# Graph attention on one core: the dense parts of the last chunk but one moved into the last eight edge groups

### What is the reference?

```python
h = relu(layernorm(x))                      # 3125 nodes, 128 features
for l in range(2):                          # two layers
    xn = layernorm(x); xp = xn + xn @ Wpos + bpos + deg * Wdeg
    q, k, v = xp @ Wq + bq, xp @ Wk + bk, xp @ Wv + bv      # 8 heads of 16
    att = clip(sum(q[dst] * k[src]) / 4, -50, 50)           # 103125 edges, sorted by dst
    aggr = segment_softmax_sum(att, v[src], dst)            # onto the nodes
    x = x + aggr @ Wo + bo
    x = x + gelu(layernorm(x) @ W1 + b1) @ W2 + b2          # 512 hidden
out = x_in + x
```

### What does the change do?

The slot tables of chunk 7 now say also where in a slot a part stands: ahead of the group's work (PRE), in its midst (MID), or behind it (POST). All its parts down to the projection of queries, keys and values stand in slots -8 to -3 relative to chunk 8's start, which are slots 195 to 200. Only its self-loop scores and values, the copy of its queries and their exponential stay behind the last group. Before, output transposes and the output projection stood in slots 196 and 197, the second layer norm and the hidden layer in slots 197 to 201, and all later parts behind the last group.

```diff
-LATE_DVE = {DVE_LN2: -5, DVE_Y: 1, DVE_LN1: 5, DVE_QKV: 12, DVE_SCORES: 13, DVE_LOOP: 15}
-LATE_PE = {PE_LN2: -4, PE_FF: -3, PE_FF + 1: -2, PE_Y: -1, PE_LN1: 5, PE_QKV: 9}
-LATE_ACT = {ACT_STD2: -6, ACT_LN2: -4, ACT_FF: -3, ACT_FF + 1: -2, ACT_STD1: 2, ACT_LN1: 5, ACT_Q: 13, ACT_LOOP: 14}
-LATE_SP = {SP_OUT: 6, SP_TABLE: 13}
+PRE, MID, POST = range(3)
+LATE_DVE = {DVE_NORM: (-8, POST), DVE_O: (-7, MID), DVE_LN2: (-7, POST), DVE_Y: (-4, MID), DVE_LN1: (-4, POST), DVE_QKV: (-3, MID),
+            DVE_SCORES: (13, POST), DVE_LOOP: (15, POST)}
+LATE_PE = {PE_OUT: (-8, POST), PE_O: (-7, PRE), PE_LN2: (-7, POST), PE_FF: (-6, PRE), PE_FF + 1: (-6, POST), PE_Y: (-5, POST),
+           PE_LN1: (-4, POST), PE_QKV: (-3, PRE)}
+LATE_ACT = {ACT_OUT: (-8, POST), ACT_STD2: (-7, PRE), ACT_LN2: (-7, MID), ACT_FF: (-6, MID), ACT_FF + 1: (-6, POST), ACT_STD1: (-4, PRE),
+            ACT_LN1: (-4, MID), ACT_Q: (13, POST), ACT_LOOP: (14, POST)}
+LATE_SP = {SP_OUT: (-3, POST), SP_TABLE: (-3, POST)}
...
-def parts_at(s, late):
+def parts_at(s, late, where=POST):
 
     for c in range(NCH) if s < GROUPS else reversed(range(NCH)):
         at = s - BASE[c]
-        if c == LATE:
-            moved = [part for part, slot in late.items() if BASE[-1] + slot == s]
-            at = moved[0] if moved else -1 if at in late else at
-        yield c, at
+        moved = [part for part, place in late.items() if c == LATE and place == (s - BASE[-1], where)]
+        for part in moved:
+            yield c, part
+        if where == POST and not moved:
+            yield c, -1 if c == LATE and at in late else at
...
                 for s in range(SLOTS):                    # TensorE
                     n = l * GROUPS + s
+                    dense_parts(l + 1, s, PRE)
                     if s + 1 < GROUPS:
                         edge_q(n + 1)
...
                 for s in range(SLOTS):                    # ScalarE
                     n = l * GROUPS + s
+                    dense_parts(l + 1, s, PRE)
                     if s < GROUPS:
                         edge_exp(n)
+                    dense_parts(l + 1, s, MID)
+                    if s < GROUPS:
                         if s + 2 < GROUPS:
                             edge_spread(n + 2)
                     dense_parts(l + 1, s)
...
                 add(1)                                    # VectorE, within edge_iteration
+                dense_parts(n // GROUPS + 1, g, MID)
                 edge_att(n)
                 add(2)
```

More of the change, by code:

```diff
@@ L1041, in ff_out, with dense_parts @@
                     mm.then_inc(full(phase, c, "y")[0], 1)
-            def dense_parts(phase, s):
-                for c, at in parts_at(s, LATE_PE):
+            def dense_parts(phase, s, where=POST):
+                for c, at in parts_at(s, LATE_PE, where):
                     nb = CHUNKS[c][1]
@@ L1241, in gelu, with dense_parts @@
                 act.activation(hT[:, f, 0:nb * P], bank_cols(phase, c, f"f{f}"), ACT.Gelu, bias=w[l][:, V_FF + f:V_FF + f + 1]).then_inc(read(phase, c, f"f{f}")[0], 1)
-            def dense_parts(phase, s):
-                for c, at in parts_at(s, LATE_ACT):
+            def dense_parts(phase, s, where=POST):
+                for c, at in parts_at(s, LATE_ACT, where):
                     b0, by = CHUNKS[c][0], blocks_by(c)
@@ L1625, in loop1_values, with dense_parts @@
                                   loops[:, b0:b0 + nb, D:AGG].unsqueeze(3).broadcast_to([P, nb, H, HD]), ALU.mult).then_inc(s_loop1, 1)
-            def dense_parts(phase, s):
-                for c, at in parts_at(s, LATE_DVE):
+            def dense_parts(phase, s, where=POST):
+                for c, at in parts_at(s, LATE_DVE, where):
                     nb = CHUNKS[c][1]
```

### What does the profiler show before the change?

One profiled execution on the slowest core, in us unless ns is written; L12 is line 12 of the kernel. 1 busy time (PEld: TensorE's weight loads), 2 busy tenths in 40 slices (PEclk: granted clock), 3 DMA queues, 4 the chain that ended last, 5 costly groups with the idle time before them and its releaser, 6 DMA issues.

```text
span 2186.1 us, 32409 instructions
## 1 busy us (share of the span) xinstructions
PE 1440.6 (66%) x8227; PEld 1259.2 (58%) x8227; DVE 1714.3 (78%) x5103; ACT 940.3 (43%) x2179; POOL 1567.6 (72%) x1669
## 2 busy tenths in 40 slices
PE   4876575666667566667676656566666667566676
PEld 3665565555556555556556555555555556565565
DVE  8759888888878878887867777787777778777776
ACT  8324343533535353534454334343343535344344
POOL 6177777777777777777727777777777777777773
PEclk8869888877978787877878677877797877778777
DMA  2365445444444444444424444444444444444442
GB/s 87 110 178 173 142 148 155 137 146 133 143 132 127 142 134 133 135 141 135 132 70 140 126 135 134 138 126 139 133 136 128 138 135 128 135 135 138 124 139 58
DMA packets 123504, 289.29 MB, mean 132 GB/s; under 512 B 31524, under 2 KB 57056, under 8 KB 123328
## 3 DMA queue, kind: packets, MB, share of 16 engines
q0 software_dynamic: 77824, 212.31, 33.6%
q1 hardware_dynamic: 45504, 74.92, 10.4%
HBM read 275.44 MB, written 8.38 MB: 130 GB/s over the span
## 4 chain that ended last, share of the span: by engine, by line
POOL 46%; issue 21%; DVE 12%; PE 10%; DMA 6%; ACT 4%; SPq 1%; DVEq 1%; ACTq 0%
POOL kvr L804 46%; DMA kvr<-kv_table,srcidx 5%; DVE agg L1709 3%; PE bank L1082 3%; PE bank L1095 2%; DVE kvr L1325 2%; DVE prod L1678 1%; DVE msg L1700 1%; PE bank L819 1%; PE bank L1018 1%; ACT apart L1282 1%; ACT onehotT L1286 1%; DVE onehot L1670 1%; PE bank L913 1%; SPq L663 1%
## 5 line engine op out<-in xcount | busy, mean ns | idle before, releaser
L804 POOL DMA_INDIRECT kvr<-kv_table,srcidx x1612 | 1528.0, 948 | 553.3 <-issue 480.1
L1082 PE MATMUL bank<-q,onehotT 128*128 x3320 | 624.6, 347 | 692.5 <-DVE prod L1678 462.1
L1082 PEld LDWEIGHTS bank<-q,onehotT 128*128 128x128 f32 x3320 | 532.7, 244 | 804.5 <-issue 803.6
L1095 PE MATMUL bank<-msg,onehot 128*128 128x136 f32 x3320 | 614.3, 345 | 4.0 <-DVE msg L1700 3.8
L1095 PEld LDWEIGHTS bank<-msg,onehot 128*128 128x128 f32 x3320 | 575.9, 253 | 5.9 <-DVE msg L1700 5.8
L1292 ACT ACTIVATE bank<-attc 128x32 f32<-128x32 f32 x404 | 81.2, 201 | 1144.0 <-DVE attc L1694 1143.4
L1709 DVE TENSOR_TENSOR agg<-agg,bank 128x136 f32 x1624 | 472.9, 291 | 49.0 <-PE bank L1095 42.8
L1678 DVE TENSOR_TENSOR prod<-kvr,bank 128x512 f32<-128x512 f32 x404 | 276.6, 685 | 294.6 <-DMA kvr<-kv_table,srcidx 254.8
L1282 ACT ACTIVATE apart<-relT,minus_p 128x512 bf16<-128x512 bf16 x416 | 293.7, 706 | 2.7 <-DMA relT<-rel_table 2.3
L1670 DVE TENSOR_TENSOR onehot<-bank,rel 128x512 f32<-128x512 f32 x416 | 283.1, 683 | 0.2
L1700 DVE TENSOR_TENSOR msg<-kvr,bank 128x512 f32<-128x512 f32 x404 | 274.6, 680 | 6.3 <-ACT bank L1292 6.2
(11 more groups left out here) (217 smaller groups left out, 848.6 us busy)
## 6 DMA issues: line engine op xcount, KB each, us to landing
relT<-rel_table SPq DMA_DIRECT2D x104, 512.0 KB, 4.2
kvr<-kv_table,srcidx POOLq DMA_INDIRECT x1612
loop_kv<-kv_table SPq DMA_DIRECT2D x25, 128.0 KB
kv_table<-qkv SPq DMA_DIRECT2D x25, 128.0 KB, 3.3
kv_table<-onehot SPq DMA_DIRECT2D x8, 256.0 KB, 2.2
w<-weights SPq DMA_DIRECT2D x2, 840.0 KB, 7.8
loops<-x_in SPq DMA_DIRECT2D x5, 320.0 KB, 5.4
q<-qkv SPq DMA_DIRECT2D x25, 64.0 KB
```

The lines of the kernel that those rows point to most:

```text
L804: pool.indirect_dma_start(kvr[:, n % RING, j, :], None, kv_table[l], bass.IndirectOffsetOnAxis(ap=srcidx[:, step:step + 1], axis=0)).then_ ...
L1082: mm = pe.matmul(bank[2][:, j * D:(j + 1) * D], onehotT[:, m % OHT, j, :], q[:, bass.ds(ranks[j + h], 1), :].rearrange("p a c -> p (a c)") ...
L1095: mm = pe.matmul(sum_ps(n, k), onehot[:, m % OH, j, :], msg[:, n % 2, j, :], start=(m, j) == of[0], stop=(m, j) == of[-1])
```

### How fast was the old version?

| | before |
|---|---|
| time, median of 3 runs (lowest, highest) | 2185.23 us (2182.8, 2187.89) |
| the profiled execution: its own time, its span | 2187.86 us, 2186.1 us |
| POOL (GpSimd) busy | 1567.6 us, 72% |
| DVE (VectorE) busy | 1714.3 us, 78% |
| PE (TensorE matmul) busy | 1440.6 us, 66% |
| ACT (ScalarE) busy | 940.3 us, 43% |
| chain that ended last, by engine | POOL 46%; issue 21%; DVE 12%; PE 10%; DMA 6%; ACT 4% |
| mean granted TensorE clock | 0.799 |

### Faster or slower?

The kernel needs nearly the same time, 0.40% more.

The kernel with the change takes 2196.86 us (median), the kernel before, beside it, 2186.24 us. The ratio is 1.0040, with a 95% interval of 1.0029 to 1.0051: slower by about 8.8 us. The ratio is that of the means over fast executions, 2195.65 and 2186.89 us; one of the changed kernel's eleven, at 2286.93 us, was in the slow state and counts in its median only. Run once more in another session the ratio was 1.0032 (1.0020 to 1.0045), about 7 us. The profiled execution took 2194.50 us, its span is 2192.4 us, against 2187.86 and 2186.1 before.

A forecast was written before the change was run, and what follows sets the result against it. GpSimd's gathers, one group in about 5 us, were taken to pace most of a layer. Behind the last gather, 2.3 + 1.2 + 0.7 - 1.5 = 2.7 us a layer, 5.4 in all, gave 2179.8 us, range 2175.5 to 2185.5.

The forecast's parts named there:

- Only the stretch behind a layer's last gather can change: Gathers on GpSimd set the pace over most of a layer; the change acts only between the last gather and what follows.
- The wait for the output projection: Last groups of a layer: VectorE's 1.94 us idle for chunk 7's output projection shrinks, gaining at most 2.3 us a layer.
- The exponential of the last group no longer waits behind chunk 7's activations: ScalarE, last group: chunk 7's hidden activations and table loads no longer precede the last exponential, gaining 1.2 us a layer.
- About 5 us of TensorE's work and 3 us of VectorE's enter slots with 1 to 2 us to spare: Slots of the last groups: chunk 7's work moved into them costs about 1.5 us a layer.
- Chunk 7's parts stand among chunk 8's: Behind the last group: chunk 7's normalisation and second matmul no longer stand among chunk 8's parts, gaining about 0.7 us a layer.
- The way to the other side: Inside the groups, cross-engine waits end the last groups some 3 us later a layer, about 2188 us; slower by over 0.2%: 0.10.

### Why was the prediction wrong?

The forecast was 2179.8 us, 5.4 us faster; it is 7 to 9 us slower. The main cause: in layer one the second matmul, the layer norm one and the projection of chunk 7, the last but one of the chunks of nodes, now run inside the last groups of edges, where they delay the last group's product by 3.6 us against the last gather (11.4 us in place of 7.8), while behind the groups TensorE, with that work gone, idles longer (8.2 and 8.3 us, 5.5 before) and is granted less of its clock (0.57 and 0.68 in two profiles, 0.84 before), so that the stretch from chunk 8's norm to the first gather of layer two grows from 21.1 us to 24.4 and 22.6, though work has left it. With layer norm one, projection and the stores of the table rows put back behind the last group the kernel took 1.0002 times the time before (0.9993 to 1.0012), against 1.0040 and 1.0032 with the change.

Point by point:

- *Only the stretch behind a layer's last gather can change.* Right for the most part, with a rest. With the change in layer two alone the time is 0.9994 of before, so the loss comes with layer one; 5.8 and 4.2 us of it lie behind its last gather in the two profiles, and some 2 us are not placed (below).
- *The wait for the output projection, 1.94 us, shrinks when the part stands in the midst of a slot, worth at most 2.3 us a layer.* Right: it was 0.23 us, and in layer one the product of group 198 starts 7.3 and 7.6 us ahead of the last gather where it started 4.8 us ahead. The gain, 2.6 and 2.8 us, was real and gone two groups later. (The bound of 2.3 was itself 0.2 too high: the last gather's start, 1112.7, and the 5.72 us that one took to land make 1118.4, not 1118.2.)
- *The exponential of the last group no longer waits behind chunk 7's activations, worth 1.2 us a layer.* Right: VectorE's wait fell from 1.42 to 0.25 us in both layers, and in layer one last product to norm went from 7.5 to 6.5 and 6.6 us. In layer two the same stretch went from 7.2 to 6.1 us in one profile and was 7.1 in the other.
- *About 5 us of TensorE's work and 3 us of VectorE's enter slots with 1 to 2 us to spare, charged at 1.5 us a layer.* This is the main step that failed, and it failed in layer one. It added up work; but the parts are a chain across three engines, and every engine runs its program in order. Second matmul, addition and statistics, normalisation, transposes, copy and projection, one behind the other, reach from 1112.47 to 1122.62 us on the chain of waits, and the last group's queries stand behind them. The products of the last three groups are 7.70 and 5.69 us apart, 3.55 and 4.01 before. From the product of group 198 to that of 201 it took 18.7 and 19.0 us where it had taken 12.6: the term was 6.1 to 6.5 us, not 1.5. With layer norm one and the projection back behind the groups that stretch took 14.15 us, and in layer two, where neither exists, 14.1 and 13.9 where it had taken 12.9, so 1.5 us was about right for the other parts, as far as single profiles tell (the kernel with the change in layer two alone had 11.6 us in layer one where the kernel before had 12.6); layer norm one and the projection are what it missed.
- *Chunk 7's parts stand among chunk 8's, worth 0.7 us a layer.* Wrong in sign, in layer one above all. VectorE ran 12 instructions fewer there, but the parts had been filling TensorE's gaps: its projection ran between chunk 8's second matmul and chunk 8's projection, which took 0.70 us a block before and up to 1.22 us after. Added up over the chain of waits from the norm to the first gather, TensorE's steps, all of them chunk 8's, took 10.3 us before and 13.9 and 12.0 after, everything else 10.7 and 10.5: the stretch grew by TensorE's matmuls alone. The forecast left the clock out altogether. That the clock sets this stretch is shown by the changed kernel with useless matmuls added in its gaps: 19.1 us in place of 24.4 and 22.6 in layer one, 10.9 in place of 14.0 and 14.6 in layer two (13.4 before the change), the clock granted at 0.99 and 1.00, and 7.3 us less in all. What isn't shown is that putting chunk 7's work back restores the clock: with its layer norm one and projection back, but not its second matmul, the stretch had 22.4 us at a clock of 0.72, hardly less than the changed kernel's better profile. The Trainium skill, "TensorE: Matmul & The Clock Gate", in the section "Part 1: The HAM clock gate (the "warmup" mystery)", states that the engine runs at 1.2 GHz when it has been idle and at 2.4 when busy, and that in a row of matmuls the place of the change varies from run to run. The traces agree on the first, since the same eight hidden matmuls took 3.78 us behind a gap and 1.99 with the gap filled. The second fits the changed kernel's 0.57 and 0.68 in this stretch.
- *The way to the other side: waits across engines inside the groups, about 3 us a layer, 2188 us.* This was the mechanism inside the groups, and being slower by over 0.2% was given one chance in ten; the clock was not in it. It was wrong for layer two, where there is no layer norm one and no projection: there last gather to last product went from 5.3 us to 4.7 and 5.0. But the gain was not kept either, since TensorE waits 2.8 us before chunk 8's transposes and runs at a clock of 0.63 and 0.56 behind it (0.75 before); from last gather to last addition it is 24.8 and 26.7 us, 25.9 before.

The stretches add up to 4.2 to 5.8 us in layer one and between -1.1 and +0.8 in layer two, 4.7 and 5.0 us in all. The two profiled executions were 6.6 and 7.4 us slower than the one before, some 2 us more, and that rest has no cause that is shown. 0.3 us of it lies outside the profiled span; the last gather of layer one is 0.8 and 1.0 us later, and layer two's gathers take 0.7 and 1.0 us longer, but over all the traces the first of these falls anywhere from 1109.8 to 1114.0 us and the second takes from 1007.4 to 1008.4, so this may be scatter. Nor is it settled how layer norm one and the projection share the whole loss: inside the groups the projection is about 3.1 us of the delay and layer norm one about 1.5, but in time, with projection and table stores alone put back, the kernel was at 1.0020 (1.0011 to 1.0030), between the two.

### What carries over to other kernels?

Filling slack with a side chain is not a matter of summing its work per engine: where every engine runs in order, a dependent chain that is laid across a few slots holds up the main work at each crossing, and its length, here 10 us for two slots, has to fit the slots. Before work is taken out of a serial stretch, ask what it does for TensorE's clock there: here it filled TensorE's waits, and without it the matmuls that were left took longer (10.3 us on the chain before, 12.0 and 13.9 after). Look at the granted clock of such a stretch of small dependent matmuls: where it is well below 1, as the 0.57 to 0.84 here, a run with useless matmuls in its gaps measures what there is to gain.

### What did the runs show of the hardware?

- Useless matmuls made the kernel faster. Twenty matmuls added in TensorE's gaps in layer one and 18 in layer two took the changed kernel from 2194.54 to 2187.26 us; its two stretches behind chunk 8's norm shrank by 3.5 to 5.4 us and by 3.1 to 3.7 us. The smaller filling (ten matmuls in layer one, eight in layer two) raised the clock only to 0.76 and 0.75, and the time, 1.0029 (1.0017 to 1.0040) of before, can't be told from that of the kernel without it (1.0032 and 1.0040).
- Between chunk 8's norm and the first gather of layer two, 19 to 24 us, the steps that were not TensorE's came to 10.5 to 11.0 us in all eight profiles, and TensorE's to 8.0 us at a granted clock of 0.99, 10.3 at 0.84, 12.0 at 0.68 and 13.9 at 0.57.
- One program, two executions in two sessions: the granted clock behind the last groups of layer one was 0.57 and 0.68, and the stretch 24.42 and 22.56 us. So a difference of 2 us in this stretch between two single profiles shows nothing by itself.
